# TensorE fillers in the sort and in the first, third and fourth layer of a graph network

## The edit

A helper multiplies the identity by a tile of zeros. It is called in four places, and writes columns of PSUM that nothing reads: two products of 512 columns at the end of each sort step; in layer 1 one of 256 columns after every second pair of chunks, two in a step; in layer 3 three of 184 columns ahead of each wait for the messages of a later piece, nine in a step; in layer 4 four of 240 columns ahead of each pair's target product, 16 in a step. In layers 1 and 3 they run with start off, and add zeros to the tail of the last accumulator bank.

```diff
@@ sort, end of a step of TensorE
                         for g in range(n):
                             done = count(b, g, 0, g)
                         done.then_inc(added, 1)
+                    keep_warm(nc, k, ps[:, 1, :], 2)
@@
+def keep_warm(nc, k, to, times, fresh=True):
+
+    n = to.shape[-1]
+    for _ in range(times):
+        nc.tensor.matmul(to, k["ident"][:, :], k["zeros4"][:, 0:n], start=fresh, stop=True, skip_group_check=True)
@@ layer 1, half_step
                     if before is not None:
                         add_pair(*before, m, blocks_before)
+                    if m % 2:
+                        keep_warm(nc, k, wide(ps)[:, WORK * 512 - 256:WORK * 512], 1, False)
@@ layer 3, add
                 for q in chunks:
+                    if q % PIECE == 0 and q:
+                        keep_warm(nc, k, wide(ps)[:, NP + NB * H:WORK * 512], 3, False)
                     if q % PIECE == 0:
                         pe.wait_ge(placed, i * (RING * PIECES) + ((j + RING) * PIECES + q // PIECE + 1))
@@ layer 4, target_rows
                 for m in range(PR):
                     pe.wait_ge(multiplied, i * (RING * PR) + ((RING - 1) * PR + j * PR + m + 1))
+                    keep_warm(nc, k, ps[:, m, 2 * WIDTH:512], 4)
                     for q in (2 * m, 2 * m + 1):
```

## What the kernel has to compute

```python
# layer 1, twice: messages and a gate from both ends of each edge, summed at the target
edge_feat = jnp.concatenate([h[src], h[dst]], axis=-1)
messages = _mlp2(edge_feat, msg_W1, msg_b1, msg_W2, msg_b2)
att = jax.nn.sigmoid(_mlp2(edge_feat, att_W1, att_b1, att_W2, att_b2))
aggregated = jax.ops.segment_sum(messages * att, dst, num_segments=num_nodes)
# layer 2: a sum of the neighbours, then a small network with a norm over the nodes
agg = jax.ops.segment_sum(x[col], row, num_segments=x.shape[0])
# layer 3: attention with one maximum for all
attn = jnp.einsum('ehd,ehd->eh', Q[edge_dst], K[edge_src]) * rel_scale[edge_rel] / np.sqrt(DH)
attn_exp = jnp.exp(attn - jnp.max(attn))
out = jax.ops.segment_sum((attn_exp / (attn_sum[edge_dst] + 1e-16))[..., None] * V[edge_src], edge_dst)
# layer 4: attention with a maximum for each target
scores = jnp.einsum('ehd,ehd->eh', q[src], k[tgt]) / np.sqrt(HEAD_DIM) + edges @ We + be
scores = scores * cons[tgt] + relu(distances @ Wd1 + bd1) @ Wd2 + bd2
w = jnp.exp(scores - segment_max(scores, tgt)[tgt])
```

## Baseline

| | |
|---|---|
| median of three runs | 8988.35 us |
| the profiled execution | 9007.68 us, span 9005.4 us |
| busy | PE 63%, PEld (weight load) 53%, DVE 54%, ACT 12%, POOL 54% |
| mean granted TensorE clock | 0.679 |
| sort (spread product L642) | 166 to 1518 us |
| layer 1, two passes (L1262) | 1636 to 4625 us |
| layer 3 (L2448) | 5916 to 7484 us |
| layer 4 (L2828) | 7651 to 8909 us |

### Profiler output for the unedited kernel

How to read it: one execution, slowest core, us unless ns; L and a number is a source line. 1 busy time by engine, 2 the same in 40 slices (tenths; PEclk the granted TensorE clock), 3 DMA queues, 4 the chain that set the end, 5 groups by cost and what they waited for, 6 DMA issues and landing times. The chain is left out here.

```text
span 9005.4 us, 135105 instructions
## 1 busy us (share of the span) xinstructions
PE 5676.8 (63%) x29088; PEld 4817.9 (53%) x29089; DVE 4886.9 (54%) x17378; ACT 1115.5 (12%) x3175; POOL 4852.9 (54%) x4715
## 2 busy tenths in 40 slices
PE   6555555677777767776778887656666665333334
PEld 5555555565666656565655555456666654233233
DVE  6555554455555545555557777445455454444545
ACT  0111111111111111111112222100000001000001
POOL 2556564555555355555527888444454441566664
PEclk6555555777777877777788899755656667555556
DMA  5333434333333233333324444333333332333332
GB/s 151 94 95 95 96 97 123 98 96 93 94 96 95 70 95 97 91 94 93 93 45 72 69 68 66 79 81 85 88 89 85 88 87 38 77 76 75 75 77 49
DMA packets 930247, 770.91 MB, mean 86 GB/s; under 512 B 586631, under 2 KB 762899, under 8 KB 928115
## 3 DMA queue, kind: packets, MB, share of 16 engines
q0 software_dynamic: 245936, 426.87, 20.0%
q1 hardware_dynamic: 675276, 329.60, 14.6%
q10 hardware_dynamic: 8960, 13.52, 0.6%
HBM read 681.88 MB, written 86.32 MB: 85 GB/s over the span
## 5 line engine op out<-in xcount | busy, mean ns | idle before, releaser
L1171 POOL DMA_INDIRECT there<-table_wide,idx x1664 | 1592.3, 957 | 1395.0 <-DVE prod L1194 609.5
L1262 PE MATMUL ps<-here,hot_t 128*128 x3328 | 1229.7, 504 | 619.5 <-DVE there L1213 580.1
L2279 POOL DMA_INDIRECT there<-table_wide,idx x832 | 790.0, 949 | 933.9 <-DVE msg L2355 454.1
L1213 DVE TENSOR_TENSOR there<-there,ps 128x512 f32<-128x512 f32 x832 | 570.1, 685 | 1164.5 <-remote 587.6
L2668 POOL DMA_INDIRECT there<-table_narrow,idx x832 | 789.8, 949 | 652.0 <-issue 247.0
L1262 PEld LDWEIGHTS ps<-here,hot_t 128*128 128x128 f32 x3328 | 737.1, 245 | 741.2 <-issue 654.1
L693 POOL DMA_INDIRECT rec<-out_recd,posd x806 | 810.6, 1006 | 570.5 <-issue 253.5
L1270 PE MATMUL ps<-relu,hot_s 128*128 128x128 f32 x3328 | 886.3, 359 | 141.6 <-DVE hot_s L1202 108.1
L2828 PE MATMUL ps<-here,hot_t 128*128 x1664 | 419.9, 430 | 839.8 <-DVE prod L2749 467.8
L1938 POOL DMA_INDIRECT partial_sums<-row_sums1a,idx1a x504 | 818.2, 1623 | 167.5 <-issue 144.8
L1270 PEld LDWEIGHTS ps<-relu,hot_s 128*128 128x128 f32 x3328 | 688.8, 239 | 335.6 <-issue 282.3
(11 more groups left out here) (495 smaller groups left out, 9802.0 us busy)
## 6 DMA issues: line engine op xcount, KB each, us to landing
locrows<-loc_row SPq DMA_DIRECT2D x416, 256.0 KB
krowd<-key_row SPq DMA_DIRECT2D x201, 256.0 KB
there<-table_wide,idx POOLq DMA_INDIRECT x2496
src_rows1a<-slot_src_row SPq DMA_DIRECT2D x42, 768.0 KB
lrowd<-lo_row SPq DMA_DIRECT2D x201, 128.0 KB
attr_raw<-in_edge_attr SPq DMA_DIRECT2D x201, 128.0 KB
there<-table_narrow,idx POOLq DMA_INDIRECT x832
rec<-out_recd,posd POOLq DMA_INDIRECT x806
```

The source lines that it names most:

```text
L1171: nc.gpsimd.indirect_dma_start(there[:, j, q, :], None, table, bass.IndirectOffsetOnAxis(idx[:, j, q:q + 1], 0)).then_inc(gathered[j][q], 16)
L1213: nc.vector.tensor_tensor(pair, pair, ps[:, WORK, :], ALU.add).then_inc(summed, 1)
L1262: last = nc.tensor.matmul(ps[:, WORK, (q % 2) * 2 * F:(q % 2 + 1) * 2 * F], hot_t[:, j % 2, q * P:(q + 1) * P], here[:, :, :].rearrange("p ...
L2279: nc.gpsimd.indirect_dma_start(there[:, j, q, :], None, table, bass.IndirectOffsetOnAxis(idx[:, j, q:q + 1], 0)).then_inc(gathered[j][q], 16)
```

## Expected

It took TensorE below full clock to lengthen the path, with zero products holding the clock at 1.0. Sort -60, layer 1 -100, layer 3 -30 and layer 4 +50 sum to -140 us: 8850 us, range 8680 to 9080.

## Timing with the edit

The kernel now needs 4.6% more time.

The changed kernel takes 9420.03 us, the median of nine runs (9373.06 to 9436.56), where the kernel before took 9000.31 us beside it: a ratio of 1.0456, 95% interval 1.0436 to 1.0476, 420 us slower. The profiled execution has a span of 9440.2 us. The mean granted clock did rise, from 0.679 to 0.808.

What follows compares the result with a forecast made beforehand.

Steps and rivals of the forecast that it cites:

- TensorE is idle there, and its idle time can be filled: Sort, layers 1, 3 and 4: TensorE busy 57%, 72%, 67% and 37%; zero products go into idle time, no work removed.
- The clock will rise: Where fillers go: TensorE's clock, 0.50 in sort, 0.79, 0.58 and 0.55 in layers 1, 3, 4, should stay at 1.0.
- Sort, forecast -60 us: Sort: at full clock the count, copy, look-up chain shortens, 0.3 us a step of 201, -60 us.
- Layer 1, forecast -100 us: Layer 1: full clock saves up to 2.1 us a step, fillers cost 1.0; half a microsecond in 208 steps, -100 us.
- Layer 3, forecast -30 us: Layer 3: VectorE waits for gathers, 560.5 us in 1350, so the clock helps little, -30 us.
- Layer 4, forecast +50 us: Layer 4: TensorE not the limit; 16 fillers add 7 us a step, ahead of target products VectorE needs, +50 us.
- The way to the other side: Layers 3 and 4: fillers long at half clock, 2 us more a step, sort wins nothing: about 9200 us; slower overall 0.29.

## Review

### Why the prediction was wrong

**The main cause.** A filler is not free in time that the profile shows as idle. Each fp32 product is two weight loads and two matmuls on TensorE, about 0.45 us in place: four took 1.79 us with 240 columns at full clock, and 1.72 us with 8 columns at half clock. In layer 4 they stand ahead of target products and transposes that VectorE waits for as soon as the gathers are in, and GpSimd, which sets the pace of the layer with its gathers of source rows, waits for VectorE: its idle time ahead of the gathers grew from 484.7 to 691.0 us, and the layer from 1257 to 1462. With the fillers of layer 4 alone the kernel was 168 us slower, with those of layer 3 alone 190, with those of the sort and layer 1 alone 32. With fillers of only 8 columns the loss was no smaller, 214 us in layer 4 and 201 in layer 3, with the clock at 0.50 and 0.53. So the loss comes with the fillers in these two layers, narrow or wide, and the clock that the wide ones keep up gives little back: 39 us of layer 4's 1479.

**"TensorE is idle there, and its idle time can be filled": the step that failed first.** The busy share of 37% in layer 4 was read as room. But TensorE's work is slow and its signals lag its records while gathers run: before the change two transposes recorded at 8100.9 and 8101.1 us reached their readers at 8112.4 and 8115.4 us. Over the layer the reader of the second came 12.0 us late in the median, and in a single run with seven of eight gathers left out never more than 2.3. Much of what looks like idle time of TensorE, ended by VectorE, is time in which VectorE waits for TensorE's own signals. The lag was there in the trace before, as a ScalarE and a VectorE instruction that wait on "a DMA" and "remote" while nothing of theirs is due. Whether it is the issuing of the gathers or the landing of their data that slows TensorE stays open.

**The clock will rise: right.** It went from 0.50 to 0.77 in the sort, 0.78 to 0.83 in layer 1, 0.61 to 0.80 in layer 3 and 0.54 to 0.83 in layer 4. Taking it for 1.0 was too high in all four.

**Sort, forecast -60 us: +13.** The fillers took the place of a wait: TensorE's idle time on the edge attributes' load fell from 308.8 to 15.6 us, its idle time on ScalarE's copy of the counts rose from 201.9 to 327.4, and GpSimd's idle time ahead of the scatters went from 570.5 to 587.9. TensorE's halved steps were not what set the pace. The step that failed is the 0.3 us a step taken off for a shorter chain.

**Layer 1, forecast -100 us: +36, and +19 with no fillers in layers 3 and 4.** Half a microsecond a step was taken off, out of a saving of 2.1 us that assumed full clock, from 0.79; it got 0.83. From 1800 to 2925 us the three products of the loop were busy about 946 us after and 1049 before (423.4 + 321.9 + 201.2 against 488.6 + 347.5 + 213.3), and the fillers 129.3 us: TensorE had more to do, not less.

**Layer 3, forecast -30 us: +172.** That the clock helps little was right, but not for the reason given, that VectorE waits for its gathers: their issue lay 22 us or more back, and its wait ended 0.02 us after the semaphore of TensorE's target products. And no price was put on the fillers. They stand ahead of the next step's target products, whose signals then came only behind the last gather: VectorE's product started in the median 2.8 us after its issue, where it had been 1.9, and GpSimd's pauses grew by 155 us. That the fillers do it by their place in TensorE's order is read from the timelines.

**Layer 4, forecast +50 us: +205.** The mechanism was named (fillers ahead of products that VectorE needs after a late gather), and its size was off by four: half a microsecond a step was taken, and it was 2. Where the two timelines were read, VectorE's release to GpSimd's next gather took 7.6 us and had taken 3.8, once in two steps.

**The way to the other side, fillers at half clock for long and 2 us more a step in layers 3 and 4: 9200 us.** By its own terms it comes to about 9300 (8988, less 100 for layer 1, plus 416 for twice 104 steps). The 2 us a step was near what came, 1.65 in layer 3 and 2.0 in layer 4; its reason was not it, as the clock was 0.80 and 0.83 there, and the loss with the fillers at about half clock was about the same.

### What to carry to other kernels

A busy share says what an engine did, not when its results could be used: before filling an engine's idle time, look how long after its record each reader of its results starts, in the very stretch. Put a filler only where no product that someone waits for comes behind it, and price it by its instructions too, two weight loads and two matmuls for fp32: at full clock six filler matmuls took 1.18 us with 184 columns and still 0.81 with 8, and narrow ones let layer 4's clock fall from 0.83 to 0.50. And ask first what a higher clock is worth: where another engine's issue sets the pace, here GpSimd's 1.25 us a gather, doubling TensorE's clock shortens nothing.

### What the runs showed of the hardware that was not expected

While GpSimd's gathers are issued and land back to back, the semaphores of TensorE's products change up to 15 us after the records of those products, in the kernel before as in the one after. The slow phase began some us into a row of gathers and ended with it: in the kernel after, gathers were issued from 8518.75 to 8537.69 us, and the semaphore of the target products changed at 8524.42, 1.5 us behind its record, and next at 8539.92, 15 us behind. With one gather in eight ScalarE read 0.3 us after the record. In such a phase TensorE's records come at 0.70 us for a weight load or a matmul, with 8 columns as with 240 (1.4 us from one matmul to the next), once some 60 of them are ahead of the signals. VectorE shows no such slowing: its reduction of a step took 1.22 us inside the slow phase (8525.08) as ahead of it (8517.84). And GpSimd's gathers went on at 1.25 us each.
